# First expert tile of a mixture layer, gathered by a one-hot product instead of an indirect DMA

**Profiler page.** One profiled execution on the slowest core, in us unless ns is written; L12 is line 12 of the kernel. 1 busy time (PEld: TensorE's weight loads), 2 busy tenths in 40 slices (PEclk: granted clock), 3 DMA queues, 4 the chain that ended last, 5 costly groups with the idle time before them and its releaser, 6 DMA issues.

```text
span 418.8 us, 7035 instructions
## 1 busy us (share of the span) xinstructions
PE 365.4 (87%) x2477; PEld 311.2 (74%) x2489; DVE 335.6 (80%) x493; ACT 288.2 (69%) x512; POOL 90.6 (22%) x105
## 2 busy tenths in 40 slices
PE   3994558779786779999999999999998998999885
PEld 0994435548664479999999999999987787887543
DVE  4999866999876999999999940499603688899986
ACT  5999857996965368676676767576643455688873
POOL 4000300000030234352523322356641000000000
PEclk9898588989996999999999999999999999999999
DMA  7700000000058266711171179483002400000002
GB/s 270 260 0 2 1 0 0 2 0 2 1 181 297 58 234 212 253 40 39 38 239 41 38 239 329 154 257 116 25 15 76 152 0 2 1 2 0 2 26 77
DMA packets 22690, 38.54 MB, mean 92 GB/s; under 512 B 2088, under 2 KB 17080, under 8 KB 22528
## 3 DMA queue, kind: packets, MB, share of 16 engines
q1 hardware_dynamic: 17120, 24.98, 17.7%
q0 software_dynamic: 2528, 7.08, 5.1%
q10 hardware_dynamic: 3008, 6.03, 4.1%
HBM read 32.97 MB, written 5.11 MB: 91 GB/s over the span
## 4 chain that ended last, share of the span: by engine, by line
PE 63%; DVE 15%; ACT 12%; issue 5%; DMA 2%; ACTq 1%; SPq 0%; DVEq 0%
PE bank L1795 20%; PE bank L1773 19%; PE bank L1591 8%; PE bank L1858 3%; PE bank L1625 2%; PE bank L1848 2%; DVE big L1286 1%; ACT yT L549 1%; PE bank L1765 1%; DVE scr L879 1%; DMA v<-in_kT 1%; DMA g<-choice_rows 1%; PE bank L1643 1%; ACT big L561 1%; ACT big L739 1%
## 5 line engine op out<-in xcount | busy, mean ns | idle before, releaser
L1773 PE MATMUL bank<-big,yT 128*128 x368 | 83.3, 379 | 0.0
L634 ACT ACTIVATE yT<-bank,big 128x128 f32<-128x128 f32 x184 | 52.5, 369 | 42.9 <-PE bank L1795 42.9
L1773 PEld LDWEIGHTS bank<-big,yT 128*128 128x128 f32 x368 | 68.1, 190 | 8.8 <-issue 0.4
L383 POOL TENSOR_TENSOR small<-small 128x2 f32<-128x2 f32 (+1 forms) x9 | 9.6, 1072 | 168.6 <-DVE small L1321 70.8
L431 POOL DMA_INDIRECT choice_rows<-yo,rowo x23 | 30.6, 1329 | 62.4 <-ACT yo L643 53.4
L416 POOL DMA_INDIRECT xg<-token_rows,rowi x23 | 32.3, 1402 | 54.3 <-PE bank L1765 34.6
L1795 PEld LDWEIGHTS bank<-ygT,big 128*128 128x128 f32 x256 | 29.8, 192 | 1.9 <-issue 1.6
L1795 PE MATMUL bank<-ygT,big 128*128 128x128 f32 x256 | 29.9, 275 | 1.4 <-ACT ygT L626 1.4
L1795 PEld LDWEIGHTS bank<-ygT,w3T 128*128 128x128 f32 x256 | 29.7, 192 | 1.6 <-issue 1.3
L1795 PE MATMUL bank<-ygT,w3T 128*128 128x128 f32 x256 | 29.9, 275 | 0.9 <-ACT ygT L626 0.9
L1603 PE MATMUL bank<-zeros,identb 128*128 128x512 bf16 x84 | 23.7, 423 | 7.6 <-POOL identb L379 5.4
(11 more groups left out here) (371 smaller groups left out, 821.3 us busy)
## 6 DMA issues: line engine op xcount, KB each, us to landing
big<-in_moe_w SPq DMA_DIRECT2D x16, 1024.0 KB, 6.9
v<-in_kT SPq DMA_DIRECT2D x2, 512.0 KB, 4.5
big<-in_gateT SPq DMA_DIRECT2D x1, 1024.0 KB, 7.0
big<-in_upT SPq DMA_DIRECT2D x1, 1024.0 KB, 9.1
big<-in_downT SPq DMA_DIRECT2D x1, 1024.0 KB, 11.3
x<-in_x_bsc SPq DMA_DIRECT2D x1, 1024.0 KB, 13.7
token_rows<-y POOLq DMA_DIRECT2D x4, 256.0 KB, 7.9
ek<-in_w3a ACTq DMA_DIRECT2D x1, 1024.0 KB, 7.2
```

Source lines behind the costliest of these rows:

```text
L634: ins = sc.activation(hT[j % 2][:, c], ps[1 + 2 * (j % 2) + c // 4][:, (c % 4) * P:(c % 4 + 1) * P], ACT.Gelu, bias=b1s[:, c, j:j + 1])
L1773: ins = te.matmul(ps[5 + 2 * (j % 2)][:, 0:C], hT[j % 2][:, c], big[:, bass.ds(at + (W2_AT + c * C), C)], start=(c == 0), stop=(c == IC - 1))
```

**Old kernel.**

- device time, median of 3 (lowest to highest): 419.41 us (417.19 to 421.05)
- the profiled execution: its own time, its span: 420.55 us, 418.8 us
- TensorE busy (products), share of the span: 365.4 us, 87%
- VectorE busy: 335.6 us, 80%
- ScalarE busy: 288.2 us, 69%
- GpSimd busy: 90.6 us, 22%
- granted TensorE clock over the span, share of full speed: 0.959
- copy of one W1 on ScalarE (line 616), mean: 1.918 us
- one indirect gather (line 416), median to landing: 4.4 us

**Computes.**

```python
def _L1_ffn_ref(x, rw1, rw2, w1, b1, w2, b2):
    logits = _gelu(x @ rw1) @ rw2
    probs = jax.nn.softmax(logits, axis=-1)
    wgt, idx = jax.lax.top_k(probs, TOP_K)
    E = w1.shape[0]
    out = jnp.zeros_like(x)
    for e in range(E):
        Ye = _gelu(x @ w1[e] + b1[e]) @ w2[e] + b2[e]
        Ce = _gelu(b1[e]) @ w2[e] + b2[e]
        for k in range(TOP_K):
            mask = idx[..., k] == e
            active = jnp.any(mask).astype(x.dtype)
            term = jnp.where(mask[..., None], Ye, Ce)
            out = out + active * wgt[..., k:k + 1] * term
    return out
...
x = x + _L0_ffn_ref(_L0_cond_ref(x, ...), ...)
x = x + _L1_ffn_ref(_L1_cond_ref(x, ...), ...)
x = x + _L2_ffn_ref(_L2_cond_ref(x, ...), ...)
x = x + _L3_ffn_ref(_L3_cond_ref(x, ...), ...)
return x
```

**Modification.** Every list begins at a tile of its own, so the first tile always belongs to expert 0 and holds its first 128 pairs. The new kernel makes the one-hot matrix of that tile (token by slot) as soon as the counts within the experts are known, and TensorE multiplies y1, which lies on chip, by it: the result is the transposed tile. W1 of expert 0, its bias column and its place in the ring are taken without the table. Three of the eight chunks of the first product of tile 0 stand ahead of the row products, the other five behind them; the second product of tile 0 is issued right after the biases of all tiles are turned, with the transposes of tile 1 inside it. The W1 copy, the tile copy and the activations of tile 0 precede the table on ScalarE. Of the keep_clock products around this stretch (14, 2, 9, 9 and 1 before), one group of 7 is left, behind the counts. The load of expert 2 no longer waits for the first gather. The one-hot matrix of the row products moves from yT to ratio, and a row of slot numbers in f32 is made at the start.

```diff
--- before.py
+++ after.py
@@ -107,6 +107,7 @@
         b1s = big[:, W1_AT + W2_AT:W1_AT + W2_AT + IC * (TILES + 1)].rearrange("p (c j) -> p c j", c=IC)
         w1c = [w3T[:].rearrange("p m n -> p (m n)").bitcast(F32), big[:, W1_AT:W1_AT + W2_AT], y1[:].rearrange("p t c -> p (t c)")]
         gcT = big[0:2 * E, RING * EW:RING * EW + NT]
+        first_in = big[:, W1_AT + HI:W1_AT + HI + NT].rearrange("p (t q) -> p t q", t=T)
         yr = [y1[:], g[:, 0].rearrange("p k (a c) -> p (k a) c", c=C)]
 
         qgu_i = scr[:, 0:3072].bitcast(I32).rearrange("p (m k h) -> p m k h", m=2, k=KC)
@@ -181,7 +182,7 @@
         iota_r = sb("iota_r", [P, P], BF16)
         iota_i = sb("iota_i", [P, 2, T], BF16)
         slot_of = sb("slot_of", [P, 3, 2 * T])
-        in_slot = yT[:, 0].bitcast(BF16).rearrange("p (n q) -> p n q", n=2 * T)
+        in_slot = ratio[:, 0, 0].bitcast(BF16).rearrange("p (n q) -> p n q", n=2 * T)
         in_tile = yT[:, 1, 0:T * TILES].bitcast(BF16).rearrange("p (n j) -> p n j", n=2 * T)
         holds = yT[:, 1, 256:256 + T * 2 * TILES].bitcast(BF16).rearrange("p (n m j) -> p n m j", n=2 * T, m=2)
         rowf = sb("rowf", [P, 2, TILES])
@@ -192,6 +193,9 @@
         last_e = sb("last_e", [P, 3, E])
         last_w2 = sb("last_w2", [P, C])
         last_g = sb("last_g", [P, IC])
+        first_b1 = sb("first_b1", [P, IC])
+        first_at = sb("first_at", [P, T])
+        count_r = sb("count_r", [P, P])
         nti = small[:, 72:80]
         tend = small[:, 80:88]
         tbase = small[:, 88:96]
@@ -226,6 +230,10 @@
         s["fx_ready"] = sem("fx_ready")
         s["identt_ready"] = sem("identt_ready")
 
+        s["first_in_ready"] = sem("first_in_ready")
+        s["first_b1_ps"] = sem("first_b1_ps")
+        s["first_b1_ready"] = sem("first_b1_ready")
+
         block = ctx.enter_context(nc.Block())
 
         HP2 = HC2 // 2
@@ -298,8 +306,6 @@
             sp.wait_ge(s["x_l0"], T)
             sp.dma_start(b1r, A["moe_b1"]).then_inc(s["ld_b1"], 16)
             for e in range(E):
-                if e == RING - 1:
-                    sp.wait_ge(ld_xg[0], 16)
                 if e == RING:
                     sp.wait_ge(s["table_ready"], 1)
                 if e >= RING:
@@ -365,6 +371,9 @@
             gp.tensor_copy(iota_p[:, 1:2], rowi[:, 0:1].bitcast(I32))
             link(gp.iota(xg[:, 0, 0:P].bitcast(I32), pattern=[[1, P]], base=0, channel_multiplier=0))
             gp.tensor_copy(iota_r[:], xg[:, 0, 0:P].bitcast(I32))
+            link(gp.iota(xg[:, 2, 0:P].bitcast(I32), pattern=[[1, P]], base=0, channel_multiplier=0))
+            link(gp.tensor_copy(count_r[:], xg[:, 2, 0:P].bitcast(I32)))
+            gp.memset(count_r[:, 0:1], -1.0)
             link(gp.iota(xg[:, 1, 0:2 * T].bitcast(I32), pattern=[[1, 2 * T]], base=0, channel_multiplier=0))
             gp.tensor_copy(iota_i[:], xg[:, 1, 0:2 * T].bitcast(I32).rearrange("p (k t) -> p k t", k=2))
             link(gp.iota(table[:, 0:TILES], pattern=[[1, TILES]], base=0, channel_multiplier=0))
@@ -410,7 +419,7 @@
                     link(gp.tensor_tensor(brf[part], brf[part], br[part], ALU.subtract))
 
             for j in range(TILES + 5):
-                if j < TILES:
+                if 1 <= j < TILES:
                     if j >= 3:
                         pool.wait_ge(s["xt_ready"], j - 2)
                     gp.indirect_dma_start(out=xg[:, j % 3], out_offset=None, in_=Y1,
@@ -422,7 +431,7 @@
                 if j >= TILES:
                     if j == TILES:
                         for b in range(3):
-                            pool.wait_ge(ld_xg[b], 16 * ((TILES + 2 - b) // 3))
+                            pool.wait_ge(ld_xg[b], 16 * ((TILES + 2 - b) // 3 - (b == 0)))
                         bias_term(0)
                     if j < TILES + 4:
                         bias_term(j - TILES + 1)
@@ -615,10 +624,6 @@
                     act.wait_ge(s["y1_stored"], 16 * (T // 2))
                 sc.activation(w1c[j % 3], big[:, bass.ds(at, W2_AT)], ACT.Copy).then_inc(s["w1_ready"], 1)
 
-            act.wait_ge(s["table_ready"], 1)
-            copy_w1(0)
-            act.wait_ge(s["b1_turned"], 1)
-            sc.activation(b1s, ps[5][:, 0:IC * (TILES + 1)].rearrange("p (c j) -> p c j", c=IC), ACT.Copy).then_inc(s["b1s_ready"], 1)
             def copy_xT(j):
                 act.wait_ge(s["xt_ready"], j + 1)
                 if j >= 2:
@@ -632,7 +637,7 @@
                     if c % 4 == 0:
                         act.wait_ge(s["ps1_ready"], 2 * j + c // 4 + 1)
                     ins = sc.activation(hT[j % 2][:, c], ps[1 + 2 * (j % 2) + c // 4][:, (c % 4) * P:(c % 4 + 1) * P], ACT.Gelu,
-                                        bias=b1s[:, c, j:j + 1])
+                                        bias=b1s[:, c, j:j + 1] if j else first_b1[:, c:c + 1])
                     if c % 4 == 3:
                         ins.then_inc(s["h1_ready"], 1)
 
@@ -643,9 +648,18 @@
                 sc.activation(yo[:, j % 2], ps[5 + 2 * (j % 2)][:, 0:C], ACT.Copy).then_inc(s["yo_ready"], 1)
 
             sc.preload_act_table(ACT.Gelu)
+            act.wait_ge(s["ld_w"], 32)
+            sc.activation(w1c[0], big[:, 0:W2_AT], ACT.Copy).then_inc(s["w1_ready"], 1)
+            act.wait_ge(s["first_b1_ps"], 1)
+            sc.activation(first_b1[:], ps[5][:, 0:IC], ACT.Copy).then_inc(s["first_b1_ready"], 1)
+            copy_xT(0)
+            act.wait_ge(s["first_b1_ready"], 1)
+            gelu_tile(0)
+            act.wait_ge(s["b1_turned"], 1)
+            sc.activation(b1s, ps[4][:, 0:IC * (TILES + 1)].rearrange("p (c j) -> p c j", c=IC), ACT.Copy).then_inc(s["b1s_ready"], 1)
+            act.wait_ge(s["table_ready"], 1)
+            copy_w1(1)
             act.wait_ge(s["b1s_ready"], 1)
-            copy_xT(0)
-            copy_w1(1)
             sc.activation(last_g[:], b1s[:, :, TILES], ACT.Gelu).then_inc(s["last_gelu"], 1)
             def load_w3():
                 act.wait_ge(s["ek_free"], 1)
@@ -671,7 +685,8 @@
                     load_rows()
                 elif j == 18:
                     load_l2()
-                gelu_tile(j)
+                if j >= 1:
+                    gelu_tile(j)
                 if j == TILES - 1:
                     sc.preload_act_table(ACT.Sigmoid)
                 if j + 1 < TILES:
@@ -1140,7 +1155,10 @@
             link(ve.scalar_tensor_tensor(nti, incl.rearrange("p (e t) -> p e t", t=T)[:, :, T - 1], 1.0 / P, last_e[:, 2], ALU.mult, ALU.add))
             ve.tensor_tensor(offs, incl, tot_ps, ALU.subtract)
             link(ve.tensor_scalar(nti, nti, MAGIC, MAGIC, ALU.add, ALU.subtract))
-            ve.tensor_tensor(offs, offs, cum_ps, ALU.add)
+            link(ve.tensor_tensor(offs, offs, cum_ps, ALU.add))
+            link(ve.scalar_tensor_tensor(first_at[:], offs[:, 0:T], 1.0, msum[:, 0:T], ALU.add, ALU.mult))
+            ve.tensor_tensor(first_in, count_r[:].unsqueeze(1).to_broadcast([P, T, P]),
+                             first_at[:].unsqueeze(2).to_broadcast([P, T, P]), ALU.is_equal).then_inc(s["first_in_ready"], 1)
             link(ve.tensor_tensor_scan(tend, onesf[:, 0:E], nti, 0.0, ALU.mult, ALU.add))
             link(ve.tensor_tensor(tbase, tend, nti, ALU.subtract))
             link(ve.scalar_tensor_tensor(tbase, tbase, float(P), last_e[:, 1], ALU.mult, ALU.add))
@@ -1733,16 +1751,36 @@
                 ins = te.matmul(ps[2][:, i * E:(i + 1) * E], hrT[:, tile_cols(i)], rw2[:], start=True, stop=True)
             ins.then_inc(s["logits"], 1)
 
+            pe.wait_ge(s["ld_b1"], 16)
+            for c in range(IC):
+                ins = te.matmul(ps[5][:, c:c + 1], b1r[:, c * P:(c + 1) * P], identf[0:E, 0:1], start=True, stop=True)
+            ins.then_inc(s["first_b1_ps"], 1)
             pe.wait_ge(s["masks_ready"], 1)
             te.matmul(ps[3][:, 0:T * E], tri[:], msum, start=True, stop=True)
             te.matmul(ps[3][:, T * E:2 * T * E], onesf[:], msum, start=True, stop=True)
             te.matmul(ps[7][:, 0:2 * T * E], onesf[:], small[:, 320:448], start=True, stop=True).then_inc(s["cum_ready"], 1)
-            keep_clock(4, 14)
+            keep_clock(4, 7)
+            pe.wait_ge(s["first_in_ready"], 1)
+            for k in range(KC):
+                for t in range(T):
+                    ins = te.matmul(ps[0][:, k * P:(k + 1) * P], y1[:, t, k * P:(k + 1) * P], first_in[:, t],
+                                    start=(t == 0), stop=(t == T - 1))
+            ins.then_inc(s["xt_ready"], 1)
+
+            def up_tile(j, chunks):
+                for c in chunks:
+                    for k in range(KC):
+                        ins = te.matmul(ps[1 + 2 * (j % 2) + c // 4][:, (c % 4) * P:(c % 4 + 1) * P],
+                                        w1c[j % 3][:, k * HI + c * P:k * HI + (c + 1) * P], ygT[:, j % 2, k], start=(k == 0), stop=(k == KC - 1))
+                    if c % 4 == 3:
+                        ins.then_inc(s["ps1_ready"], 1)
+
```

(35 more changed lines are left out.)

**Effect.** New time over old: 0.9875, so faster.

| | median | lowest to highest |
|---|---|---|
| before | 418.75 us | 417.19 to 421.05 |
| after | 414.52 us | 413.32 to 415.14 |

The ratio after to before is 0.9875, 95% interval 0.9839 to 0.9911: 1.25% or about 5.2 us faster. It isn't the quotient of the two medians, which lie 4.2 us (1.0%) apart; the interval covers both. Timed again beside other kernels, it was 0.9888 (0.9851 to 0.9926). The spans of the two profiled executions are 418.8 and 413.4 us.

The account below looks back on a forecast made before the run. A chain of small steps sets the time up to the first tile, then TensorE paces the tile loop; the third tile's first product moves from 160.67 to near 155.4, 5.2 us earlier, giving 414.3 us, between 411.5 and 418.0.

Parts of the forecast that it names:

- the bound: Loop over expert tiles: TensorE paces it from the third tile's first product, so time won before, 5.2 us, carries to the end.
- The cost on VectorE: One-hot tile made ahead of the slots: with a small step about 1.5 us, delaying everything behind it on VectorE.
- The gather product: TensorE's 16 products of 128 columns for tile 0: 3.6 us at full clock, ending near 138.9 us.
- the strongest way to the other side: Half clock doubles gather and first product (7 us more), tile 1's indirect gather lands late: 424 us; slower had chance 0.07.
- Its other half: Tile 1's indirect gather lands late behind the weights now loaded sooner; part of the 424 us case.
- The sum from there: TensorE steps after the gather: copy 139.4, three eighths 140.8, row products 141.3, first product 143.5, biases 145.5, second product 149.3.
- the start of tile 2's first product: Third tile on TensorE: starts near 155.4 us, when ScalarE has finished tile 1's activations, 5.2 us earlier than 160.67.
- the start of tile 1: Tile 1's first product on TensorE: starts at 149.7 us, after ScalarE's copies, behind tile 0's second product ending at 149.3.
- the step from tile 1 to tile 2: From tile 1's first product at 149.7 us to tile 2's near 155.4, after ScalarE's activations: 5.7 us.

**Why the prediction was right.**

The forecast of 414.3 us, faster by a little over 1%, was met by 414.52 us, and for the reason given; that it came so close is in part luck, as the bound shows below. The main cause is that tile 0 no longer goes through row list and indirect gather: TensorE multiplies the rows that lie on chip by a one-hot matrix, and runs tile 0 in time in which it had idled or run products without use. Counted from the start of the products that count the pairs of each expert ("the counts product"), tile 0's first product starts at 8.75 us instead of 16.84 and tile 2's, the third tile, at 24.2 instead of 30.2. With the one-hot product taken out, tile 0 gathered by the indirect DMA again and keep_clock products filling the time, the whole gain was gone (ratio to before 1.0070, interval 1.0036 to 1.0105; tile 2's first product 30.8 us behind the counts product, 30.2 before and 24.2 in the changed kernel), although W1, bias and ring place of expert 0 were still free of the table.

Point by point:

- The bound. The forecast said that TensorE paces the loop from the third tile on, and that what is won before it is carried to the end. Counted from the counts product, 6.0 us were won at tile 2's first product, 5.8 at the end of the tiles, and 5.1 at the end of the span. So it held for the tiles; 0.7 us went behind them, where the kernel before took 102.0 us and the changed one 102.6 and, profiled again, 102.3. Why isn't shown. The forecast had 5.2 us both at tile 2 and at the end: too little won by 0.8 and too little lost by 0.9, which cancel.
- The cost on VectorE. About 1.5 us was forecast for the small step and the one-hot pass; they took from 133.08 to 134.50, 1.4 us. The row list came as much later, counted from the counts product (at 141.69 us instead of 140.59), without harm, since tile 0 no longer needs it and tile 1's transposes at 147.50 didn't wait for their rows.
- The gather product (TensorE's product by the one-hot matrix). Forecast 3.6 us at full clock, measured 3.65, and 3.88 when the same kernel was profiled again and its clock came back a little later. The forecast read "full" from a row of the kernel before that has a mean of 0.86 over 134 to 138 us. And it depends on the seven keep_clock products: without them the gather product took 5.80 us and tile 2 came 1.9 us later, or 1.6 us beside the second profile (the kernel's ratio was 0.9925 instead of 0.9875, with intervals that overlap). This was the strongest way to the other side, and it costs up to 2 us, not 7, since the clock came back within the product. Its other half, tile 1's indirect gather landing late behind the weights, didn't come.
- The sum from there. Each step up to the second product was forecast within 0.5 us: gather product done 138.9 (138.40; its own terms, one-hot matrix at 134.9 and 3.6 us, give 138.5), first part of the first product done 140.8 (140.54), row products 141.3 (140.94), first product 143.5 (143.26), bias products 145.5 (145.15), second product 149.3 (149.02). The bias products were to wait for the table; it was ready at 143.03, and they started behind the first product.
- The largest miss in the sum is the start of tile 2's first product, forecast 155.4, measured 154.39. 0.7 us of it is the start of tile 1, forecast 149.7 "after ScalarE's copies" and measured 149.02, right behind the product ahead of it: the copy ended at 148.88, since the transposes stand inside that product. 0.3 us of it is the step from tile 1 to tile 2, forecast 5.7 us and measured 5.37. Of the whole, 0.3 us was there before the change acts (counts product at 130.21 instead of 130.50).
- What it left out. The load of expert 2's weights no longer waits for the first gather. The forecast named this only as a risk. It is a condition of the gain: with that wait put back alone, ScalarE waited 5.75 us for the weights, ahead of tile 1's activations, and the kernel was at 1.0019 of before (0.9977 to 1.0061). In the kernel before the same wait could go without any effect (1.0014), because TensorE was busy with other tiles until it reached tile 2 at 160.67 us.

The split of tile 0's first product into three chunks ahead of the row products (which make the row list) and five behind them is worth, at tile 2's first product, 1.0 us against none ahead (the hole between the tile's arrival at 138.96 and the last one-hot pass for the row products at 140.15 takes just three), and 3.6 us against all eight ahead, where the table comes late, TensorE idles 2.15 us and its clock falls after that. Transposing tile 1 inside the second product is worth 0.6 us. These are differences between single profiles, and the changed kernel differs from itself by 0.3 us.

A further 0.9 us lay in TensorE's wait at 153.49 us for the copy of tile 2. With tile 2's transposes inside tile 1's first product the wait was gone, tile 2's first product came 23.4 us behind the counts product, and the ratio to before was 0.9848 (0.9814 to 0.9882), beside 0.9888 (0.9851 to 0.9926) for the changed kernel on the same chip; the timed difference alone isn't proven.

**What to carry to other kernels.**

Where an indirect gather stands on the critical path and the rows lie on chip, a one-hot product can stand in for it: here 1.4 us on VectorE and 3.65 us on TensorE let the first tile start 8.1 us earlier behind the counts, and 7.1 us earlier than in the changed kernel with the indirect gather put back. When the work of one tile moves ahead, look at once for what the next tiles wait for: a wait ahead of a weight load that cost nothing before became worth the whole 5 us. Time freed on TensorE needs its clock as well; price the filler products by the product behind them (7 of them, nearly 2 us) before removing them, and don't put more of them than the wait is long: in one profile 11 in place of the 7 ran at the lower clock and held up the gather product by 1.0 us after its one-hot matrix was ready.

**What the runs showed of the hardware.**

- A TensorE that the profile shows as busy can lose its clock. In the kernel after it was busy 3.96 of the 4 us from 126 to 130 us, with products of 8 columns and of one column; the granted clock was 1.00 in 126 to 127 us and 0.50 (1.2 GHz) from 128 to 134. With the products of one column replaced by 12 products of 512 columns, and 10 instead of 7 such products behind the counts, TensorE was busy 3.48 us in 126 to 130 and the clock stayed at 1.00 (2.4 GHz) from 126 to 138 us. In the Trainium skill, TensorE: Matmul & The Clock Gate, section "Part 1: The HAM clock gate", the gate follows how busy the engine has been; with the profile's busy time taken for that, the clock would have stood higher where the profile has 3.96 us busy than where it has 3.48. The traces show the opposite, and the measurement decides. The products differ in rows and number format too, so these runs don't say which of it matters.
- A fall can move: with wide products ahead of the counts and the one-column products behind them, the counts took 0.7 us less and the gather product 1.8 us more. With six wide products among the one-column ones the clock still fell, at about 130 us (0.98 in 126 to 130, 0.59 in 130 to 134).
- An idle stretch was paid for twice: 2.15 us of waiting for the table, then 1.96 us of bias products, were followed by ten instructions at 3.58 us instead of 2.36.
- A DMA of 1024 single values (4 KB) for the bias column, with nothing waiting for it, took 5.3 us to land and cost nothing that these traces show.
- The start of the counts lay at 129.95 to 130.50 us in the profiles with a clock of 0.67 between 40 and 60 us, and at 127.19 to 129.77 in those with 0.74 or 0.75. So single times scatter by 3 us, more than most of the effects studied here. That the clock in the first layer is the cause isn't shown.
